# Four layers of graph attention: another prologue, and the adjacency packed two chunks ahead

**Profile.** One profiled execution on the slowest core, in us unless ns is written; L12 is line 12 of the kernel. 1 busy time (PEld: TensorE's weight loads), 2 busy tenths in 40 slices (PEclk: granted clock), 3 DMA queues, 4 the chain that ended last, 5 costly groups with the idle time before them and its releaser, 6 DMA issues.

```text
span 4324.1 us, 96787 instructions
## 1 busy us (share of the span) xinstructions
PE 4138.4 (96%) x42322; PEld 4106.4 (95%) x42322; DVE 3730.6 (86%) x8069; ACT 1056.1 (24%) x1637; POOL 6.5 (0%) x31
## 2 busy tenths in 40 slices
PE   4899999999989999999979999999996799999999
PEld 4899999999989999999979999999995799999999
DVE  5788878888889999999978888888887899999998
ACT  4566666666401111111111101101101100000000
POOL 0000000000000000000000000000000000000000
PEclk6899999999989999999989999999998899999999
DMA  6788888888400000000010000000000000000000
GB/s 190 225 264 259 258 264 259 265 257 263 151 11 16 13 16 16 11 16 16 11 50 14 11 16 14 11 16 14 11 11 8 11 15 15 16 16 16 12 15 13
DMA packets 367268, 333.48 MB, mean 77 GB/s; under 512 B 12800, under 2 KB 359168, under 8 KB 366848
## 3 DMA queue, kind: packets, MB, share of 16 engines
q1 hardware_dynamic: 366848, 327.34, 24.2%
HBM read 305.93 MB, written 21.36 MB: 76 GB/s over the span
## 4 chain that ended last, share of the span: by engine, by line
PE 94%; issue 4%; ACT 2%; DVE 1%; POOL 0%; ACTq 0%; POOLq 0%; DVEq 0%
PE acc L862 86%; PE acc L869 2%; PE ps_pack L814 2%; PE ps_wh L789 2%; PE ps_wh L781 1%; ACT e L942 1%; ACT hT L948 0%; DVE t L525 0%; PE ps_bc L838 0%; ACT wh L954 0%; ACT diag L995 0%; ACT xnew L1020 0%; POOL packer L414 0%; DVE xnew L677 0%; DVE q L632 0%
## 5 line engine op out<-in xcount | busy, mean ns | idle before, releaser
L862 PE MATMUL acc<-vals,q 128*128 128x129 f32 x33280 | 3881.8, 277 | 34.0 <-DVE q L632 34.0
L862 PEld LDWEIGHTS acc<-vals,q 128*128 128x128 f32 x33280 | 3779.2, 192 | 44.7 <-DVE q L632 28.4
L632 DVE SCALAR_TENSOR_TENSOR q<-rrow,R,mask 128x512 f32<-128x512 f32 x4160 | 2969.1, 748 | 306.6 <-PE acc L862 97.8
L965 ACT ACTIVATE adj_bf<-adj_int,threshold 128x1024 bf16<-128x1024 int32 x480 | 546.2, 1147 | 262.0 <-PE ps_pack L814 252.4
L604 DVE TENSOR_SCALAR mask<-bits 128x512 uint16<-128x512 uint16 (+1 forms) x2080 | 442.7, 288 | 19.1 <-ACT taurow L1002 10.4
L1020 ACT ACTIVATE xnew<-acc,rec 128x128 f32<-128x128 f32 x192 | 54.5, 366 | 893.3 <-DVE rec L658 893.3
L814 PEld LDWEIGHTS ps_pack<-packer,adj_bf 128*128 128x128 bf16 x4096 | 176.7, 97 | 10.3 <-issue 3.4
L814 PE MATMUL ps_pack<-packer,adj_bf 128*128 128x32 bf16 x4096 | 180.3, 177 | 1.2
L942 ACT ACTIVATE e<-xnew,nm,rs 128x128 f32<-128x128 f32 x228 | 93.7, 483 | 247.8 <-DVE nm L471 247.8
L948 ACT ACTIVATE hT<-ps_wh 128x512 f32<-128x512 f32 x65 | 38.8, 597 | 444.0 <-PE ps_wh L781 444.0
L781 PE MATMUL ps_wh<-ident,e 128*128 128x128 f32 x260 | 48.4, 317 | 82.1 <-ACT e L942 82.1
(11 more groups left out here) (100 smaller groups left out, 737.7 us busy)
## 6 DMA issues: line engine op xcount, KB each, us to landing
adj_int<-in_adj_dram SPq DMA_DIRECT2D x512, 512.0 KB, 4.7
rrow<-rows_of_layers SPq DMA_DIRECT2D x60, 256.0 KB, 3.2
xin<-x_between_layers SPq DMA_DIRECT2D x33, 256.0 KB, 2.7
x_between_layers<-xnew SPq DMA_DIRECT2D x32, 256.0 KB, 2.6
xin<-in_x_dram SPq DMA_DIRECT2D x24, 256.0 KB, 5.3
x_of_layer<-xnew SPq DMA_DIRECT2D x17, 256.0 KB, 2.3
wh_of_layer<-wh SPq DMA_DIRECT2D x1, 4096.0 KB, 15.9
xin<-x_of_layer SPq DMA_DIRECT2D x16, 256.0 KB, 2.8
```

Of the source, the lines that this page charges most:

```text
L632: nc.vector.scalar_tensor_tensor(q[:, j % RING, :], rrow[:, g.parity, :], column(R, c * JC + j), mask[:, buf, j, :], ALU.max, ALU.mult).th ...
L862: last = nc.tensor.matmul(a[:, b // 2, at:at + F + 1], q[:, j % RING, b * P:(b + 1) * P], vals[:, t, :], start=(t == 0 and b % 2 == 0), st ...
L965: nc.scalar.activation(adj_bf[:, to, :, :], adj_int[:, slot, :, :], ACT.Sigmoid, scale=STEEP, bias=threshold[:, 0:1]).then_inc(adj_binary, 1)
```

**Timings so far.**

| what | value |
|---|---|
| time, median of 3 runs | 4327.49 us (4324.77 to 4327.91) |
| the profiled execution: its time, its span | 4326.3 us, 4324.1 us |
| TensorE matmul busy over the span | 4138.4 us (96%) |
| VectorE, ScalarE busy | 3730.6 us (86%), 1056.1 us (24%) |
| TensorE 60 to 90 us: busy, granted clock | 17.78 us, 0.56 |
| VectorE, ScalarE busy 60 to 90 us | 17.70 us, 13.63 us |
| DMA 60 to 90 us | 204 GB/s |
| start of the prologue's first square root (ScalarE) | 19.84 us |
| TensorE 600 to 700 us (sweep 0): busy, granted clock, DMA | 99.81 of 100 us, 1.00, 258 GB/s |
| TensorE 1300 to 2000 us: busy, granted clock | 700.00 of 700 us, 1.00 |

**Computes.**

```python
h = jnp.maximum(_layernorm(x, axis=-1), 0.0)
x = x + _L0_gnn_ref(h, adj, L0_gnn_W, L0_gnn_a)      # and L1, L2, L3 in the same way

def _L0_gnn_ref(h, adj, W, a):
    Wh = h @ W
    e = (Wh @ a1)[:, None] + (Wh @ a2)[None, :]
    e = jnp.where(e >= 0, e, ALPHA * e)
    scores = jnp.where(adj > 0, e, NEG_BIG)
    attention = jax.nn.softmax(scores, axis=1)
    return attention @ Wh
```

**Patch.** The prologue reads x in 4 chunks of 2048 rows into the buffer of vals and normalises it there on VectorE, chunk by chunk; ScalarE's rectifier moves into the copy of hT. Transposes, hT and projections have two buffers each (the second in acc). The loop is straight code. Adjacency pieces are made -1/+1 by ScalarE's Sign in the prologue too, in a ring of 4, and packed two chunks ahead: the prologue packs 16 pieces instead of 32, and the sweep the rest, in pairs, so that 16 pack matmuls follow each other. The copy to bits turns the signed sums into words (scale 0.5 and a bias). Masks of sweep 0 alternate between two buffers. taurow moves into adj_bf's storage.

```diff
-BIN_RING = 2
-STEEP = 2.0 ** 20
+BIN_RING = 4
+BATCH = 2
+LEAD = 2
+WORD_MAX = 2.0 ** 16 - 1.0
...
+def ahead(g, c):
+
+    return (g, c + LEAD) if c + LEAD < CHUNKS else (after(g), c + LEAD - CHUNKS)
...
-        taurow = sb("taurow", [P, W], F32)
...
+        taurow = adj_bf[:, :, :, :].rearrange("p a b c -> p (a b c)").bitcast(F32)[:, 0:W]
+
+        x_rows_0 = vals[:, :, 0:F]
+        stats_0 = q[:, 0, 0:KT * 6].rearrange("p (t n) -> p t n", n=6)
+        mean2_0, ve_0, rt_0, sd_0, rs_0, nm_0 = number, den, t2, s1_of_2, kappa, tau
+        hT_0 = [hT, e]
+        turned_0 = [acc[0][:, b, :] for b in range(2)]
+        projected_0 = [projected, acc[1][:, :, 0:2 * (F + 2)].rearrange("p a (b f) -> p a b f", b=2)]
...
+            def load_x(c):
+                t = slice(c * JC, (c + 1) * JC)
+                sp.dma_start(x_rows_0[:, t, :], x.rearrange("(t p) f -> p t f", p=P)[:, t, :]).then_inc(x_in_0[c], 16)
+
+            load_x(0)
...
-            load_rows(5, x_rows, Group(0, 0))
-
-            def first_loads(m, last):
-                for n in range(4):
-                    g = Group(m * 2 + n // 2, n % 2)
-                    for j in range(2):
-                        load_piece(m * QP + (2 * n + j), (2 * n + j) % ADJ_RING, 0, m * QP + (2 * n + j))
-                    if not (last and n == 3):
-                        if not isinstance(g.value, int) or g.value >= 1:
-                            sp.wait_ge(h_ready[0], g.value)
-                        load_rows(5, x_rows, after(g), [xin, xnew][1 - g.parity])
-
-            every_quad(sp, first_loads)
+            for i in range(LEAD * QP):
+                load_piece(i, i % ADJ_RING, 0, i)
...
-                            if more:
-                                to = after(g)
-                                load_piece(to.value * PIECES + i, i % ADJ_RING, to.value, i)
+                            to, c = ahead(g, i // QP)
+                            if to is g or more:
+                                n = c * QP + i % QP
+                                load_piece(to.value * PIECES + n, n % ADJ_RING, to.value, n)
...
-            nc.gpsimd.memset(threshold[:, :], -STEEP / 2).then_inc(consts_ready, 1)
+            nc.gpsimd.memset(threshold[:, :], -0.5).then_inc(consts_ready, 1)
...
-            def binary(m, i):
-
-                slot, n = i % ADJ_RING, m * QP + i
-                dve.wait_ge(adj_in[slot], (m * (QP // ADJ_RING) + i // ADJ_RING) * 16 + 16)
-                if not isinstance(n, int) or n >= BIN_RING:
-                    dve.wait_ge(adj_packed, n + (1 - BIN_RING))
-                nc.vector.tensor_scalar(adj_bf[:, i % BIN_RING, :, :], adj_int[:, slot, :, :], 0, None, ALU.is_gt)\
-                    .then_inc(adj_binary, 1)
-
-            def first_rows(m, last):
-                for n in range(4):
-                    g = Group(m * 2 + n // 2, n % 2)
-                    first_scales(g, not isinstance(m, int) or m > 0 or n > 0, not (last and n == 3))
-                    for j in range(2):
-                        binary(m, 2 * n + j)
-
-            every_quad(dve, first_rows)
...
+            first = Chain(dve, first_chain)
+
+            def first_stats(c):
+
+                t = slice(c * JC, (c + 1) * JC)
+                dve.wait_ge(x_in_0[c], 16)
+                for n in range(c * JC, (c + 1) * JC):
+                    last = nc.vector.bn_stats(stats_0[:, n, :], x_rows_0[:, n, :])
+                first(last)
+                nc.vector.tensor_tensor(mean2_0[:, t], stats_0[:, t, 1], stats_0[:, t, 4], ALU.add)
+                nc.vector.tensor_tensor(ve_0[:, t], stats_0[:, t, 2], stats_0[:, t, 5], ALU.add)
+                first(nc.vector.tensor_tensor(rt_0[:, t], stats_0[:, t, 1], stats_0[:, t, 4], ALU.subtract))
+                first(nc.vector.tensor_tensor(rt_0[:, t], rt_0[:, t], rt_0[:, t], ALU.mult))
+                first(nc.vector.scalar_tensor_tensor(ve_0[:, t], rt_0[:, t], F / 4.0, ve_0[:, t], ALU.mult, ALU.add))
+                nc.vector.tensor_scalar(ve_0[:, t], ve_0[:, t], 1.0 / F, EPS, ALU.mult, ALU.add)\
+                    .then_inc(var_ready[0], 1)
+
+            def first_scales(c):
+
+                t = slice(c * JC, (c + 1) * JC)
+                dve.wait_ge(sd_ready[0], c + 1)
+                first(nc.vector.reciprocal(rs_0[:, t], sd_0[:, t]))
+                first(nc.vector.tensor_tensor(rt_0[:, t], rs_0[:, t], rs_0[:, t], ALU.mult))
+                first(nc.vector.tensor_tensor(rt_0[:, t], rt_0[:, t], ve_0[:, t], ALU.mult))
+                first(nc.vector.tensor_scalar(rt_0[:, t], rt_0[:, t], -0.5, 1.5, ALU.mult, ALU.add))
+                first(nc.vector.tensor_tensor(rs_0[:, t], rs_0[:, t], rt_0[:, t], ALU.mult))
+                first(nc.vector.scalar_tensor_tensor(nm_0[:, t], mean2_0[:, t], -0.5, rs_0[:, t], ALU.mult, ALU.mult))
+                for n in range(c * JC, (c + 1) * JC):
+                    last = nc.vector.tensor_scalar(x_rows_0[:, n, :], x_rows_0[:, n, :], rs_0[:, n:n + 1],
+                                                   nm_0[:, n:n + 1], ALU.mult, ALU.add)
+                    if n % BLOCKS == BLOCKS - 1:
+                        last.then_inc(norm_ready[0], 1)
+
+            first_stats(0)
+            for c in range(CHUNKS):
+                if c + 1 < CHUNKS:
+                    first_stats(c + 1)
+                first_scales(c)
...
-                buf = 0 if sw == 0 else c % 2
+                buf = c % 2
                 if sw == 0:
-                    if not isinstance(done, int) or done > 0:
-                        dve.wait_ge(q_ready[0], done)
                     dve.wait_ge(bits_ready, g.value * CHUNKS + (c + 1))
...
-            def pack(pieces_before, chunks_before, i, slot):
-
-                if i == 0 and (not isinstance(chunks_before, int) or chunks_before > 0):
-                    pe.wait_ge(bits_ready, chunks_before)
-                pe.wait_ge(adj_binary, pieces_before + 1)
-                for t in range(AJ):
-                    at = (i * AJ + t) * WORDS
-                    for b in range(BLOCKS):
-                        last = nc.tensor.matmul(ps_pack[:, at:at + WORDS], adj_bf[:, slot, b, t * P:(t + 1) * P],
-                                                packer[:, b, :], start=(b == 0), stop=(b == BLOCKS - 1))
-                last.then_inc(adj_packed, 1)
-
-
-            def first_rows(m, last):
-                for n in range(4):
-                    g = Group(m * 2 + n // 2, n % 2)
-                    transposes(0, g)
-                    for j in range(2):
-                        pack(m * QP + (2 * n + j), m, 2 * n + j, j)
-                    project(0, g)
-
-            every_quad(pe, first_rows)
+            def pack(to, c, n):
+
+                first = to.value * CHUNKS + c
+                if n == 0 and (not isinstance(first, int) or first > 0):
+                    pe.wait_ge(bits_ready, first)
+                for i in range(n, n + BATCH):
+                    pe.wait_ge(adj_binary, to.value * PIECES + (c * QP + i + 1))
+                    for t in range(AJ):
+                        at = (i * AJ + t) * WORDS
+                        for b in range(BLOCKS):
+                            last = nc.tensor.matmul(ps_pack[:, at:at + WORDS],
+                                                    adj_bf[:, i % BIN_RING, b, t * P:(t + 1) * P], packer[:, b, :],
+                                                    start=(b == 0), stop=(b == BLOCKS - 1))
+                    last.then_inc(adj_packed, 1)
+
+            def first_transposes(g):
+
+                pe.wait_ge(norm_ready[0], g + 1)
+                if g >= 2:
+                    pe.wait_ge(hT_ready[0], g - 1)
+                for b in range(BLOCKS):
+                    last = nc.tensor.transpose(turned_0[g % 2][:, b * P:(b + 1) * P],
+                                               x_rows_0[:, g * BLOCKS + b, :], ident[:, :])
+                last.then_inc(tr_done[0], 1)
+
+            def first_project(g):
+
+                pe.wait_ge(hT_ready[0], g + 1)
+                if g >= 2:
+                    pe.wait_ge(wh_ready[0], g - 1)
+                for b in range(BLOCKS):
+                    last = nc.tensor.matmul(projected_0[g % 2][:, b // 2, b % 2, :], hT_0[g % 2][:, b, :], w_sb[:, 0, :],
+                                            start=True, stop=True)
+                last.then_inc(wh_done[0], 1)
+
+            first_transposes(0)
+            for g in range(GROUPS):
+                if g + 1 < GROUPS:
+                    first_transposes(g + 1)
+                first_project(g)
+                if g % BATCH == BATCH - 1:
+                    pack(Group(0, 0), g // QP, g % QP - (BATCH - 1))
...
-                    if sw == 0 and more and j % AJ == AJ - 1:
-                        to = after(g)
-                        pack(to.value * PIECES + t // AJ, to.value * CHUNKS + c, j // AJ, (j // AJ) % BIN_RING)
+                    if sw == 0 and j % (AJ * BATCH) == AJ * BATCH - 1:
```

(110 more changed lines are left out.)

**Forecast.** No engine bound the prologue before; afterwards the busiest engine sets its pace, while TensorE is saturated in the sweep. 47 us gained less 4.7 us is about 43 us off: 4285 us, 8 times in 10 between 4272 and 4299.

**After the run.** The edit saved 1.8% of the run time.

The change makes the kernel faster: 4249.38 us (4249.05 to 4249.70, 4 runs) against 4326.77 us (4324.77 to 4327.91, 4 runs of the kernel before beside it), ratio 0.9822, 95% interval 0.9805 to 0.9839.

What follows compares the result with a forecast made beforehand.

Steps and rivals of the forecast that it cites:

- runs of 16 save next to nothing: Sweep of layer 0: weight loads follow at 37 ns within a run of packs, no gap at its ends, so longer runs gain little.
- a loss of 4.7 us: Sweep of layer 0: 16 of group 0's pieces now packed there, at 0.30 us per run of 8 packs, cost 4.7 us.
- 42 to 52 us earlier: Prologue: groups overlap, so the first product of the sweep starts at 79 to 89 us instead of 130.84 us.
- 2.8 us of ScalarE per group: Prologue: hT copy 0.8 us, wh and s copy 0.8 us and one adjacency piece 1.147 us, about 2.8 us per group.
- the lower end of the estimate: Prologue loop: 16 groups take 45 us at the least, of a stated 45 to 56 us.
- the upper end of the estimate, 56 us: Prologue loop: 16 groups take 56 us at the most, of a stated 45 to 56 us.
- The tail of 9 us: End of the prologue: about 9 us from the last projection's copy to the sweep's first product, same as before.
- the start, forecast at about 20 us: Start of the prologue: the first sd comes at about 20 us, as before, since weights and constants gate it.
- Sign, lead and double masks: Sweep of layer 0: sign for sigmoid, two chunks of lead and double masks relieve only engines that TensorE does not wait for.
- The forecast's way to a slower kernel: Single pack buffer, emptied by ScalarE between other duties, makes TensorE wait about 0.9 us in each of 64 chunks: 4342 us; slower 0.03.

**Why the prediction was wrong.**

The forecast was 77 - 43 = 34 us short: 25 us of it in the sweep, most of the rest in the prologue. The direction was right.

**What failed: "runs of 16 save next to nothing".** The forecast read in the trace that the weight loads of 8 packs follow each other at 37 ns, with no gap at the ends of the run, and took 37 ns for the price of a pack at any run length. But one run length can't tell a price per pack from a price per run, and 37 ns was only the mean of a run: record by record, the matmuls of 8 packs start 25 to 28 ns apart, and the border behind them costs extra. The matmuls into acc between 404 and 416 us in the kernel before (durations, ns, min/median/max):

```profile
L862 PE MATMUL acc<-vals,q x93: 272/275/357, 403.7 to 416.0; 128*128 128x129 f32 x93
```

The one of 357 ns is the first behind each run of packs. The next starts 0.193 us after it, where these matmuls otherwise start 0.111 us apart; that is 0.08 us per run, the same behind runs of 8, 16 and 32. Runs of 8, 16 and 32 packs, timed in the changed kernel, take 0.29, 0.49 and 0.89 us: 0.025 us per pack and 0.09 us for the run. In the sweep, where TensorE is saturated, each run saved is time saved. Two pieces packed together in the kernel before, with nothing else changed but the buffers that this needs, made it 23.2 us faster; single pieces put back in the sweep of the changed kernel made it 30.3 us slower, 6.9 us of that by a new wait for the copy of the words. That is the whole gain of the sweep (20.7 us, net of the 16 pieces moved into it), where the sum had a loss of 4.7 us. The Trainium skill ("TensorE: Matmul & The Clock Gate", section "Wait — 56ns, not 53.3ns?") says that the distance from one matmul to the next never falls below about 25 ns, however few columns there are. The difference between runs of 16 and of 32, (0.89 - 0.49) / 16 = 0.025 us, agrees; read beside the 37 ns of the runs of 8, that figure would have left 12 ns times 8 per run to be explained.

**What was right, but undersized: the prologue, "42 to 52 us earlier".** It came 55.4 us earlier. The mechanism, groups overlapped and ScalarE's work as the pace, was right: with the rectifier given back to ScalarE alone its busy share was 30.00 of 30 us and the kernel 21.2 us slower, and with all 32 pieces in the prologue 11.8 us slower. Two sizes were off. First, 2.8 us of ScalarE per group was a sum of durations, and these overlap. One group of the changed kernel's prologue on ScalarE, in order of time (start, length):

```profile
40.51 0.60 ACT L1016 ACTIVATE hT<-acc 128x512 f32<-128x512 f32 x1
...
40.98 0.21 ACT L1016 ACTIVATION_READ_ACCUMULATOR hT<-acc 128x1 f32 x1
...
41.08 0.61 ACT L1023 ACTIVATE wh<-acc 128x512 f32<-128x512 f32 x1
...
41.55 0.20 ACT L1025 ACTIVATE s<-acc 128x8 f32<-128x8 f32 x1
41.61 1.18 ACT L995 ACTIVATE adj_bf<-adj_int,threshold 128x1024 bf16<-128x1024 int32 x1
...
42.65 0.62 ACT L1016 ACTIVATE e<-acc 128x512 f32<-128x512 f32 x1
```

The lengths add up to 2.80 us, yet the next group starts after 2.14 us; an instruction starts some 0.1 us before the last one ends. With the waits that are left, 16 groups took 40.5 us, below the 45 us at the lower end of the estimate. Second, the upper end of the estimate, 56 us, priced TensorE at its low clock; but the changed prologue ran mostly at the high one (granted 0.89 between 30 and 60 us, where the kernel before had 0.50; 13 of 16 projections in 1.06 to 1.16 us).

**What the prologue's gain is made of.** The main cause of the 55 us is that a group's transposes no longer wait for ScalarE's rectifier, which moved to VectorE (the normalisation) and into the copy of hT. The rectifier was both 1.65 us of work per group on ScalarE and the link that held the transposes back. One group of the kernel before (start, length, idle before it):

```profile
111.75 0.60 ACT L948 ACTIVATE hT<-ps_wh 128x512 f32<-128x512 f32 x1 [0.75 <-PE ps_wh L781]
...
112.49 2.10 PE L789 MATMUL ps_wh<-w_sb,hT 128*128 128x130 f32 x8 [0.37 <-ACT hT L948]
...
114.63 0.60 ACT L954 ACTIVATE wh<-ps_wh 128x512 f32<-128x512 f32 x1 [2.10 <-PE ps_wh L789]
...
115.18 1.64 ACT L942 ACTIVATE e<-xnew,nm,rs 128x128 f32<-128x128 f32 x4
...
116.87 1.11 PE L781 MATMUL ps_wh<-ident,e 128*128 128x128 f32 x4 [2.28 <-ACT e L942]
...
118.02 0.60 ACT L948 ACTIVATE hT<-ps_wh 128x512 f32<-128x512 f32 x1 [1.21 <-PE ps_wh L781]
```

It was one chain of 6.3 us (111.75 to 118.02), in which copy of hT, projection, copies of wh and s, rectifier and transposes waited for each other while TensorE ran at its low level. Given back to ScalarE alone, in the changed kernel, the rectifier costs 21.2 us; the order put back alone costs 3.4 us (with a 3.1 us wait for the copy of the words taken away by the same edit); both together cost 57.8 us, and the first product comes at 133.1 us against 130.8 us in the kernel before. Read from that last kernel, moving the rectifier alone gains 54.5 us and the order alone 36.6 us. So either change frees the transposes of ScalarE, by their input (VectorE's normalisation) or by an order in which rectifier and transposes run ahead of their use; then the groups overlap. Packing 16 pieces there in place of 32 doesn't shorten such a chain: with both put back it takes 6.3 us per group with either number.

With the overlap TensorE goes over to the high level. That its shorter waits are the reason fits these traces, but was not tested by itself. The transposes and projections of a group take 1.11 + 2.10 us in the low level and 0.60 + 1.16 us in the high one, so for these two the level is worth 16 x 1.45 = 23 us at most. The second buffers alone are worth 8.5 us.

**What held.** The tail of 9 us was as forecast; the start, forecast at about 20 us, came a little later (first square root at 21.75 us, 1.9 us later than before). The 16 pieces moved into the sweep cost 8 runs of 0.49 us, 3.9 us where 4.7 us stood in the sum. Sign, lead and double masks brought no more than 2 us in the sweep. The forecast's way to a slower kernel, that the single pack buffer makes TensorE wait in each chunk, did not come about in the sweep: between 90 and 1100 us TensorE never waited. With runs of 8 it did, for 6.4 us, 0.5 us at a time. In the prologue the buffer made it wait once, 3.1 us at 52.10 us for ScalarE's copy of the first chunk's words:

```profile
52.10 0.61 PE L822 MATMUL ps_pack<-packer,adj_bf 128*128 128x32 bf16 x16 [3.08 <-ACT bits L1001]
```

The next group's hT came 4.50 us after the last there, not 2.14 us, and TensorE's clock fell to the low level during the wait (8 projection records in 1.82 us behind it). An earlier copy, alone in the changed kernel, was not tried.

The measured sum: 55.4 (prologue) + 20.7 (sweep 0) + 1.2 (rest) = 77.3 us.

**What to carry to other kernels.**

Small matmuls between large ones have a price per run as well as one per matmul, and one run length doesn't show it: look for a second length in the same trace, or time one, before calling a merge worthless; where the engine is saturated, merge them as far as the buffers allow (runs of 32 gave another 8.4 us here). In a stage in which no engine is bound, write down the chain of one group and see which step on it could be given to an engine that has its input early; taking it off the chain can be worth far more than its own length (here 54.5 us for 16 x 1.65 = 26 us of work), since the others then overlap and TensorE's clock may rise. Take the pace of an engine from the distance between starts, not from the sum of mean durations.

**What the runs showed of the hardware that was not expected.**

- A run of bf16 packs with 32 columns between float32 matmuls costs about 0.09 us beside 0.025 us per pack (0.29, 0.49, 0.89 us for 8, 16, 32), and 0.08 us of it lies behind the first float32 matmul that follows (0.193 us to the next start, not 0.111). The run of 8 in the kernel before has the same cost, with values of 0 and 1 and one wait per piece as in all others. Whether it is the change of the type, the change of the column count or something else at the border was not tried, and stays open.
- With the groups one after the other and the rectifier on ScalarE, TensorE is busy 16.0 to 16.6 of 30 us throughout the prologue and stays at the low level: 8 projection records take 2.10 us at 26.9 us and still at 121 us. The granted clock of these stretches nevertheless reads 1.00. The trace has no clock record before 136.6 us, and the profile shows a stretch without a record as 1.00; with the order alone put back the first record stands at 42.3 us, and there the projections go from 2.10 us (at 38.5 us) to 1.16 us (at 42.7 us). Ahead of its first record the clock has to be read from durations.
- With the order alone put back, the four times spread over 5.5 us (4251.4 to 4256.8), where the other kernels spread over 0.7 to 3 us. In the profiled execution, the slowest of the four, the projections took 2.10 us up to the one at 38.5 us and 1.16 us from 42.7 us on; a later or earlier rise of the clock would give such a spread, but this was only seen in one execution.
